# Order of VectorE's work at the end: the scores of batches 0 and 1 ahead of the expert rows of batches 2 and 3

## The chip, the core and the metric

The kernel runs on one core of a Trainium2 chip. The metric is the device time of one execution in microseconds, lower is better. A core has TensorE (PE in the profile), VectorE (DVE), ScalarE (ACT), GpSimd (POOL) and SyncE (SP, which issues transfers), each with its own list of instructions, and they meet through semaphores.

## What is computed

Two layers over 4 batches of 512 tokens, width 128, each layer an attention on a context of 77 rows and then a feed-forward part, both on layer-normed input and added to x:

```
x = x + L0_xattn(layernorm(x), ctx)   # 16 heads
x = x + L0_ffn(layernorm(x))          # 8 experts of 128x512, the best 2 for each token
x = x + L1_xattn(layernorm(x), ctx)   # one head: softmax(q k^T / sqrt(128)) v
x = x + L1_ffn(layernorm(x))          # base matrix plus LoRA, gated by a softmax over 8 experts
```

The change lies where the second line ends and the third and fourth are computed.

## The kernel before

The first attention and the experts (39 tiles of 128 token rows, gathered, computed, and scattered to the tensor expert_rows by GpSimd) fill the first 300 us. Then a last part follows, here called the end, in which each batch b (4 tiles of 128 tokens, 128 columns) goes through a chain over all engines. Each engine follows a list of its own, written out by hand: PE_END (line 103), ACT_END (line 105) and DVE_END (line 106). An engine takes the entries of its list strictly as they stand, and each entry starts with waits on semaphores. The entries, in the order in which one batch goes through them:

- c (DVE, `combine`, line 1259): waits for the transferred expert rows, adds the two weighted expert rows to X (8 instructions, for batch 3 only 4, as GpSimd does the other half at lines 544 and 548), then layer norm statistics at lines 807 and 810 (`norm_stats`).
- POOL (`scale_and_offset`, lines 427 to 437) makes scale and offset of the statistics, in batch order. For batch 3 it makes the scale alone (`rstd_of`).
- n (`norm3`): ACT normalizes X into XN for batches 0 to 2 (line 767), DVE for batch 3 (`n3`, line 817).
- x (PE, an integer 0 to 3 in PE_END: `part`, line 1790): transposes XN into a PSUM bank, ps_T. ACT copies it out to TF (line 749, the same integer in ACT_END).
- s on PE (`scores1`, line 1805): the scores, into PSUM bank ps_A0 or ps_A1.
- s on DVE (`scores1`, lines 1277 to 1280): waits for `sc_filled`, which PE's s raises; adds the key bias, takes the row maximum, scales it.
- e (ACT, line 754): the exponentials, 4 per batch, which wait for DVE's s (`negmax1_done`).
- p (PE, integers 4 to 7, ACT's copies likewise) and v (PE, line 1814): transposes of the probabilities, and the product with the values.
- a (DVE, `attend1`, lines 1285 and 1287): adds the attention to X, then statistics again. From there m (norm), y (transposes), b (line 1828), g, o, z, l (line 1836) and f (line 1324, the result) are the last feed-forward part.

Of PE's list, what matters is the order 0, eight filler matmuls of line 1845 whose result nobody reads, 1, s0, 2, s1, 3, s2, 4 (p0), s3, 5 (p1), v0. The scores of batch 0 thus follow the transposes of batch 1, and those of batch 1 the transposes of batch 2. Of ACT's list: n0, 0, n1, 1, n2, 2, e0, 3, e1, 4, e2.

Of the kernel before, what the change touches and what calls it, by code (L numbers as in the profile page):

```python
# [94 lines left out]
def a_job(kind, b, n):  # L95
# [7 lines left out]
PE_END = [0, 1, "s0", 2, "s1", 3, "s2", 4, "s3", 5, "v0", 6, "v1", 7, "v2", 8, "v3", 9, "b0", 10, "b1",  # L103
          11, "l0", "b2", 12, 13, "b3", "l1", 14, "l2", 15, "l3"]
ACT_END = ["n0", 0, "n1", 1, "n2", 2, "e0", 3, "e1", 4, "e2", 5, "e3", 6, 7, "m0", 8, "m1", 9, "m2", "g0", 10, "g1", 11, 12, "g2", 13, "g3", 14, 15]
DVE_END = ["c0", "c1", "c2", "c3", "s0", "n3", "s1", "s2", "s3", "a0", "a1", "a2",
           "a3", "g0", "m3", "o0", "g1", "o1", "f0", "g2", "o2", "g3", "o3", "f1", "f2", "f3"]
WARM, WARM_END = 16, 8

# [27 lines left out]
def xattn_moe_xattn_lora_kernel(nc, x, early, plain, rows, tables, select, mask_t, pad_t, w_gate, w_up, w_down, out):  # L137
    with ExitStack() as stack:
# [654 lines left out]
        def _(dve):  # L793
# [525 lines left out]
            def finish(b):  # L1319
                dve.wait_ge(lora_filled, b + 1)  # L1320
                dve.wait_ge(pool_x, B + b + 1)
                for n in range(2):
# [5 lines left out]
                    "f": finish}  # L1328
            for what in DVE_END:
                todo[what[0]](int(what[1]))  # L1330
# [582 lines left out]
```

## Time and profile before

| | |
|---|---|
| median of 3 runs | 363.3 us (359.9 to 367.64) |
| profiled execution | 361.21 us, span 359.4 us |
| busy PE, DVE, ACT, POOL | 82%, 54%, 41%, 44% of the span |
| granted TensorE clock, mean | 0.92 |
| start of DVE's first c | 300.43 us |
| start of the last f | 355.92 us |

The span is from the first to the last instruction. Busy shares are averages over stages that are very different: up to 300 us TensorE sets the pace, and in the end the batches pass from engine to engine. All times in rows are microseconds from the start of the span.

### The profile page before, as it was taken

Reading aid. Unit: us, or ns where it says so; the run is one execution under the profiler, and the core shown is the slowest. Engines: PE = TensorE matmul, PEld = TensorE weight load, DVE = VectorE, ACT = ScalarE, POOL = GpSimd, SP = SyncE. Lnnn points to the kernel's source line nnn. Section 1 sums busy time; section 2 is a strip of 40 time slices with the busy share of each in tenths; the row PEclk is TensorE's granted clock in tenths of the full one; section 3 lists DMA queues with packets and bytes.
Section 4 is the critical chain, followed back from the end, with each engine's and each line's share of the span. In section 5 each row is a group of like instructions: output and inputs, shape, how many; then the busy total and the mean of one; then the engine's idle time right before and its main releaser. Section 6 shows DMA issues by size and latency. Waiting matters only on the chain.

```text
span 359.4 us, 5927 instructions
## 1 busy us (share of the span) xinstructions
PE 295.9 (82%) x1868; PEld 244.7 (68%) x1869; DVE 192.9 (54%) x660; ACT 148.1 (41%) x313; POOL 158.6 (44%) x179
## 2 busy tenths in 40 slices
PE   2788998889899999988898599999999960575594
PEld 2455786778678879867784498888778850374483
DVE  4885476735355666269743233333333325978844
ACT  3424256432643341643622235444444530595321
POOL 5760149726235000622717455656656343716600
PEclk9989699999899996999999989999999996698658
DMA  6930002620300300200201111111112108000013
GB/s 156 282 130 2 0 0 86 175 93 0 89 1 3 88 2 0 58 25 16 59 16 44 29 39 37 44 44 37 44 37 47 32 31 232 1 2 1 2 29 88
DMA packets 21034, 18.88 MB, mean 53 GB/s; under 512 B 2279, under 2 KB 17383, under 8 KB 21012
## 3 DMA queue, kind: packets, MB, share of 16 engines
q1 hardware_dynamic: 18516, 13.48, 13.1%
q0 software_dynamic: 2496, 5.12, 5.3%
q8 instruction: 12, 0.20, 0.2%
q14 instruction: 10, 0.08, 0.1%
HBM read 13.94 MB, written 4.65 MB: 52 GB/s over the span
## 4 chain that ended last, share of the span: by engine, by line
PE 62%; DVE 17%; issue 5%; ACT 5%; POOL 3%; DMA 3%; another core or an unknown queue 3%; SPq 0%; DVEq 0%; ACTq 0%
PE ps_acc L1566 9%; PE ps_acc L1442 8%; PE ps_acc L1577 4%; PE ps_A L1337 4%; PE ps_A L1396 3%; PE ps_B L1421 3%; PE ps_A L1339 2%; PE ps_A L1338 2%; PE ps_B L1339 2%; PE ps_B L1337 2%; PE ps_B L1338 2%; PE ps_B L1429 2%; DVE sb_negmax L878 2%; PE ps_B L1422 2%
## 5 line engine op out<-in xcount | busy, mean ns | idle before, releaser
L512 POOL DMA_INDIRECT expert_rows<-sb_work,sb_didx x39 | 38.5, 986 | 45.7 <-DVE sb_work L1183 39.5
L505 POOL DMA_INDIRECT sb_work<-normed_rows,sb_gidx x39 | 37.7, 968 | 22.7 <-issue 9.4
L1176 DVE TENSOR_TENSOR sb_work<-sb_work,ps_B 128x512 f32<-128x512 f32 x39 | 26.7, 686 | 38.1 <-PE ps_B L1339 21.1
L616 ACT ACTIVATE sb_probs<-ps_B 124x512 f32<-124x512 f32 (+1 forms) x40 | 23.9, 596 | 53.7 <-PE ps_B L1429 53.4
L1442 PEld LDWEIGHTS ps_acc<-sb_vblk,sb_probs 124*128 124x128 f32 (+1 forms) x320 | 43.0, 204 | 1.8 <-issue 0.3
L878 DVE TENSOR_REDUCE sb_negmax<-ps_A 128x4 f32<-128x308 f32 x64 | 28.2, 472 | 28.0 <-PE ps_A L1397 27.8
L1566 PE MATMUL ps_acc<-sb_down_w,sb_TF 128*128 x312 | 42.7, 281 | 0.1
L698 ACT ACTIVATE sb_work<-ps_A 128x512 f32<-128x512 f32 x39 | 23.3, 598 | 46.4 <-PE ps_A L1339 33.9
L1442 PE MATMUL ps_acc<-sb_vblk,sb_probs 124*128 124x27 f32 (+1 forms) x320 | 41.5, 272 | 0.1
L1566 PEld LDWEIGHTS ps_acc<-sb_down_w,sb_TF 128*128 128x128 f32 x312 | 38.7, 195 | 1.3 <-issue 1.0
L434 POOL TENSOR_SCALAR sb_offset<-sb_mv 128x4 f32<-128x4 f32 x13 | 3.1, 239 | 69.9 <-DVE sb_mv L810 69.6
L706 ACT ACTIVATE sb_TF<-ps_acc 128x512 f32<-128x512 f32 x39 | 23.3, 597 | 21.1 <-PE ps_acc L1577 16.6
L1396 PE MATMUL ps_A<-sb_kq_hi,sb_QA 128*128 128x308 f32 x64 | 25.9, 443 | 6.2 <-DVE sb_negmax L878 3.7
L487 POOL TENSOR_TENSOR sb_gate_up_w<-sb_work,sb_gate_up_w 128x1024 fp32r<-128x1024 f32 x8 | 19.6, 2469 | 23.4 <-ACT sb_gate_up_w L623 23.2
L1183 DVE COPY sb_work<-ps_acc 128x128 f32<-128x128 f32 x39 | 11.3, 290 | 31.2 <-PE ps_acc L1566 25.6
L1337 PE MATMUL ps_A<-sb_gate_up_w,sb_T_hi 128*128 x39 | 19.2, 494 | 9.7 <-DVE sb_T_lo L1167 9.0
L1577 PE MATMUL ps_acc<-sb_pl,sb_work 128*128 128x128 f32 x156 | 24.3, 279 | 2.3 <-DVE sb_work L1183 2.2
L1790 PE MATMUL ps_T<-sb_pl,sb_XN 128*128 128x128 f32 x32 | 6.8, 352 | 20.8 <-ACT sb_XN L767 20.8
L1577 PEld LDWEIGHTS ps_acc<-sb_pl,sb_work 128*128 128x128 f32 x156 | 18.1, 143 | 8.2 <-issue 3.4
L1396 PEld LDWEIGHTS ps_A<-sb_kq_hi,sb_QA 128*128 128x128 f32 x64 | 13.3, 208 | 11.4 <-DVE sb_negmax L878 6.6
L1397 PE MATMUL ps_A<-sb_sel,sb_Z 128*128 128x308 bf16 x64 | 20.4, 324 | 0.0
L1421 PE MATMUL ps_B<-sb_QA,sb_kq_hi 128*124 128x512 f32 (+1 forms) x40 | 19.5, 488 | 1.0 <-ACT sb_probs L616 1.0
(299 smaller groups left out, 646.5 us busy)
## 6 DMA issues: line engine op xcount, KB each, us to landing
sb_work<-in_w_gate SPq DMA_DIRECT2D x8, 256.0 KB, 6.3
sb_work<-in_w_up SPq DMA_DIRECT2D x8, 256.0 KB, 3.3
sb_down_w<-in_w_down SPq DMA_DIRECT2D x8, 256.0 KB, 3.8
sb_work<-expert_rows SPq DMA_DIRECT2D x8, 256.0 KB, 4.7
sb_X<-in_x SPq DMA_DIRECT2D x4, 256.0 KB, 5.7
normed_rows<-sb_XN SPq DMA_DIRECT2D x4, 256.0 KB
out<-sb_X SPq DMA_DIRECT2D x4, 256.0 KB, 2.3
sb_work<-normed_rows,sb_gidx POOLq DMA_INDIRECT x39
```

What stands on the lines that cost most here:

```text
L505: pool.indirect_dma_start(out=G[:, n, :], out_offset=None, in_=normed_d[0:TOK // 2, :] if s < EARLY else normed_d, in_offset=bass.Indirect ...
L512: pool.indirect_dma_start(out=expert_d, out_offset=bass.IndirectOffsetOnAxis(ap=didx[:, s:s + 1], axis=0), in_=Y[:, n, :], in_offset=None) ...
L616: act.activation(probs[0:rows_of(c), n % 3, :], ringB[n % 2][0:rows_of(c), :], ACT.Exp, scale=DK ** -0.5).then_inc(exp_done, 1)
L698: act.activation(SG[:, u, :], ringA[u][:, :], ACT.Silu).then_inc(silu_done, 1)
L878: dve.tensor_reduce(negmax[:, t, h0:h0 + GH], ringA[job % 2][:, 0:GH * SK].rearrange("p (h k) -> p h k", k=SK), AX_X, ALU.max, negate=True ...
L1176: dve.tensor_tensor(HH[:, u, :], SG[:, u, :], ringB[u][:, :], ALU.mult).then_inc(h_done, 1)
L1337: pe.matmul(where_, lh, rh, start=start, stop=False, skip_group_check=True)
L1396: pe.matmul(o, QA[:, b % 2, half, t * P:(t + 1) * P], keys, start=True, stop=False)
L1421: pe.matmul(o, first, QA[:, u, half, :], start=True, stop=False, skip_group_check=True)
L1442: ins = pe.matmul(accs[t // 2][:, a:a + 3 * OC], probs[0:m, n % 3, t * P:(t + 1) * P], vblk[0:m, b, c, :], start=(c == 0 and t % 2 == 0), ...
L1566: ins = pe.matmul(accs[u][:, 0:D], TF[:, 1 + u, c * P:(c + 1) * P], down_w[:, bass.ds(e * FF + c * P, P)], start=(c == 0), stop=(c == FC - 1))
L1577: ins = pe.transpose(accs[u][:, c * P:(c + 1) * P], HH[:, u, c * P:(c + 1) * P], ident)
```

## The change

One line of the list of VectorE is changed:

```
-DVE_END = ["c0", "c1", "c2", "c3", "s0", "n3", "s1", "s2", "s3", "a0", "a1", "a2",
+DVE_END = ["c0", "c1", "s0", "c2", "s1", "c3", "n3", "s2", "s3", "a0", "a1", "a2",
            "a3", "g0", "m3", "o0", "g1", "o1", "f0", "g2", "o2", "g3", "o3", "f1", "f2", "f3"]
```

No instruction is added or removed, and the lists of the other engines stay. On VectorE, before the change, from the end of c1 (BN_AGGR is its last instruction) on; ps_A0 holds the scores of batches 0 and 2, ps_A1 those of 1 and 3:

```order
L810 BN_AGGR sb_mv<-sb_stats 128x2 x4
L1259 SCALAR_TENSOR_TENSOR sb_X<-sb_work,sb_wts,sb_X 128x128 x8
L807 BN_STATS sb_stats<-sb_X 128x6 x4
L810 BN_AGGR sb_mv<-sb_stats 128x2 x4
L1259 SCALAR_TENSOR_TENSOR sb_X<-sb_work,sb_wts,sb_X 128x128 x4
L807 BN_STATS sb_stats<-sb_X 128x6 x4
L810 BN_AGGR sb_mv<-sb_stats 128x2 x4
L1277 TENSOR_TENSOR sb_probs<-ps_A0,sb_bias1 128x4x77
L1279 TENSOR_REDUCE sb_nm1<-sb_probs 128x4
L1280 TENSOR_SCALAR sb_nm1<-sb_nm1 128x4
L817 TENSOR_SCALAR sb_XN<-sb_X,sb_mv,sb_rstd 128x128 x4
L1277 TENSOR_TENSOR sb_probs<-ps_A1,sb_bias1 128x4x77
```

And from the same place after the change, up to c3's first instructions:

```order
L810 BN_AGGR sb_mv<-sb_stats 128x2 x4
L1277 TENSOR_TENSOR sb_probs<-ps_A0,sb_bias1 128x4x77
L1279 TENSOR_REDUCE sb_nm1<-sb_probs 128x4
L1280 TENSOR_SCALAR sb_nm1<-sb_nm1 128x4
L1259 SCALAR_TENSOR_TENSOR sb_X<-sb_work,sb_wts,sb_X 128x128 x8
L807 BN_STATS sb_stats<-sb_X 128x6 x4
L810 BN_AGGR sb_mv<-sb_stats 128x2 x4
L1277 TENSOR_TENSOR sb_probs<-ps_A1,sb_bias1 128x4x77
L1279 TENSOR_REDUCE sb_nm1<-sb_probs 128x4
L1280 TENSOR_SCALAR sb_nm1<-sb_nm1 128x4
L1259 SCALAR_TENSOR_TENSOR sb_X<-sb_work,sb_wts,sb_X 128x128 x4
```

s0 moved ahead of c2, s1 ahead of c3, and n3 now follows s1. TensorE's list at this place, the same before and after (ps_T0 and ps_T1 take the transposes in turn, the last row is s2):

```order
L1790 MATMUL ps_T1<-sb_pl,sb_XN 128x128 x4
L1805 MATMUL ps_A0<-sb_second_w,sb_TF 128x78 x4
L1790 MATMUL ps_T0<-sb_pl,sb_XN 128x128 x4
L1805 MATMUL ps_A1<-sb_second_w,sb_TF 128x78 x4
L1790 MATMUL ps_T1<-sb_pl,sb_XN 128x128 x4
L1805 MATMUL ps_A0<-sb_second_w,sb_TF 128x78 x4
```

These are the transposes of batch 1, s0, the transposes of batch 2, s1, the transposes of batch 3, s2: nothing moved here.

## Rows read from the trace of the kernel before

**Rows 1.** Busy time in two stretches: length, engines, PEclk, DMA share, GB/s

```profile
300.43:314.10 13.67, 5.29 (x24) 3.30 (x24) 13.22 (x60) 4.55 (x11) 9.65 (x17) 0.57 0.38 100
314.10:359.40 45.30, 29.95 (x176) 26.02 (x176) 29.39 (x124) 20.26 (x66) 12.61 (x20) 0.78 0.08 24
```

**Rows 2.** The chain that ended last: start, us, what; 304 to 322 us

```profile
304.10 1.06 DVE sb_X L1259 x4
...
307.64 1.57 DVE sb_X L1259 x4
...
311.70 0.08 issue
...
315.63 0.14 issue
...
320.38 0.63 PE ps_T L1790 x4
...
321.97 0.19 DVE sb_sum L1285
```

**Rows 3.** Timeline of DVE: start, us, engine, line, operation, [idle before <-releaser]

```profile
313.65 0.38 DVE L810 BATCH_NORM_AGGREGATE sb_mv<-sb_stats 128x2 f32<-128x6 f32 x4
314.10 0.48 DVE L1277 TENSOR_TENSOR sb_probs<-ps_A,sb_bias 128x308 f32<-128x308 f32 x1
...
315.12 0.17 DVE L1280 TENSOR_SCALAR sb_nm<-sb_nm 128x4 f32<-128x4 f32 x1
315.58 1.12 DVE L817 TENSOR_SCALAR sb_XN<-sb_X,sb_mv,sb_rstd 128x128 f32<-128x128 f32 x4 [0.28 <-POOL sb_rstd L428]
317.29 0.48 DVE L1277 TENSOR_TENSOR sb_probs<-ps_A,sb_bias 128x308 f32<-128x308 f32 x1 [0.59 <-PE ps_A L1805]
```

**Rows 4.** Timeline of PE, 308 to 314 us

```profile
308.77 1.11 PE L1790 MATMUL ps_T<-sb_pl,sb_XN 128*128 128x128 f32 x4 [15.31 <-ACT sb_XN L767]
309.68 3.10 PE L1845 MATMUL ps_B<-sb_sel,sb_tab 128*128 128x512 bf16 x8
312.61 0.60 PE L1790 MATMUL ps_T<-sb_pl,sb_XN 128*128 128x128 f32 x4
313.05 1.01 PE L1805 MATMUL ps_A<-sb_second_w,sb_TF 128*128 128x78 f32 x8
```

**Rows 5.** Timeline of ACT, n0, copy 0 and copy 3

```profile
307.07 1.65 ACT L767 ACTIVATE sb_XN<-sb_X,sb_offset,sb_rstd 128x128 f32<-128x128 f32 x4 [13.38 <-POOL sb_offset L437]
309.92 0.60 ACT L749 ACTIVATE sb_TF<-ps_T 128x512 f32<-128x512 f32 x1 [1.20 <-PE ps_T L1790]
...
318.30 0.58 ACT L749 ACTIVATE sb_TF<-ps_T 128x512 f32<-128x512 f32 x1
```

**Rows 6.** Timeline of POOL, while DVE ran c2

```profile
307.00 1.26 POOL L548 TENSOR_TENSOR sb_X<-sb_X,sb_work 128x512 f32<-128x512 f32 x1
```

**Rows 7.** Stretches between changes of the granted clock, columns as in rows 1

```profile
293.50:298.40 4.90, 0.00 (x0) 0.00 (x0) 0.93 (x4) 0.19 (x1) 1.45 (x2) 1.00 0.18 55
298.50:312.00 13.50, 3.23 (x10) 1.75 (x11) 11.26 (x50) 3.73 (x9) 7.99 (x14) 0.50 0.54 143
...
329.20:335.90 6.70, 5.59 (x25) 5.00 (x24) 4.35 (x22) 4.26 (x10) 5.21 (x8) 0.50 0.01 2
...
339.50:349.50 10.00, 8.43 (x34) 7.30 (x35) 4.98 (x29) 2.13 (x5) 0.05 (x1) 0.50 0.09 26
349.70:356.00 6.30, 4.82 (x35) 3.70 (x33) 3.30 (x16) 1.41 (x3) 0.00 (x0) 1.00 0.27 76
```

**Rows 8.** Timeline of PE, matmuls of lines 1828 and 1836 at either clock

```profile
335.75 1.27 PE L1828 MATMUL ps_A<-sb_pl,sb_TF 128*128 128x144 f32 x8
...
342.11 2.07 PE L1836 MATMUL ps_acc<-sb_second_w,sb_TF 64*128 64x128 f32 x8 [0.68 <-ACT sb_TF L749]
344.11 2.29 PE L1828 MATMUL ps_B<-sb_pl,sb_TF 128*128 128x144 f32 x8
...
349.94 1.16 PE L1836 MATMUL ps_A<-sb_second_w,sb_TF 64*128 64x128 f32 x8
```

## The prediction, made before the changed kernel ran

> **What bounds the end now.** I read the stretches first, then the chain of waits, then each engine's timeline. From 300.43 to 314.10 us VectorE is busy 13.22 of 13.67 us and TensorE 5.29 [rows 1]: here VectorE, with c0 to c3, is the bound. From 314.10 on no engine is full, and the chain of waits goes from engine to engine. In that chain [rows 2] the reader should see that the step which counts is c2, not s0: c2 ends at 311.70, GpSimd and ScalarE normalize batch 2, TensorE starts its transposes at 315.63 + 0.14 = 315.77, and ScalarE does e0 and e1 only behind that; the transposes of batch 1's probabilities follow at 320.38. VectorE's timeline [rows 3] has s0 at 314.10, right behind c3, whose last instruction ends at 313.65 + 0.38 = 314.03. TensorE's [rows 4] has PE's s0 from 313.05 to 314.06. So the scores of batch 0 come 0.04 us before VectorE asks for them. They had no chance to lie about: there is no waiting result that an earlier s0 could pick up.
>
> **What the change does, step by step.** The work is the same, so only the waits are to be priced.
>
> *Wait 1, s0 in front of c2.* c1 ends at 307.64, where c2 starts now [rows 2]. PE's s0 needs, in its own list, the transposes of batch 0 (308.77), eight fillers (309.68 to 312.78) and the transposes of batch 1 (312.61) [rows 4]. None of these depends on c2 or c3, so s0 ends at 314.06 as before, and VectorE stands still from 307.64 to 314.10, or 6.46 us. s0 takes 315.12 + 0.17 - 314.10 = 1.19 us [rows 3] and ends at 315.29, exactly when it ended before, so nobody gets anything earlier. Behind it are queued c2, s1, c3 and n3. c2 then costs what c1 cost, 307.64 - 304.10 = 3.54 us [rows 2], against 4.06 now; I give back the 0.5 us because c2 ran beside GpSimd's addition of line 548 (307.00 to 308.26) [rows 6], and then GpSimd will be idle, waiting for c2. c2 ends at 315.29 + 3.54 = 318.83 instead of 311.70: **7.1 us late**.
>
> *Wait 2, s1 in front of c3.* PE's s1 stands behind the transposes of batch 2, and these need c2. From c2's end to DVE's s1 the trace has 317.29 - 311.70 = 5.59 us [rows 2, 3] through GpSimd, n2, transposes and PE's s1. Before, c3 and s0 lay in that gap. Now VectorE has nothing there. s1 starts at 318.83 + 5.59 = 324.42 and ends 1.19 later at 325.61. c3 takes 314.03 - 311.70 = 2.33, to 327.94. GpSimd's scale and n3 take from 314.03 to 315.58 + 1.12 = 316.70, so 2.67 [rows 3], to 330.61. Then 0.14 of issue as in [rows 2] and 0.60 for the transposes as at 312.61 [rows 4], and ScalarE can copy batch 3's at 331.35. Before, that copy began at 318.30 [rows 5], held by e0. The copy stands in front of e1 in ScalarE's list, e1 in front of p1, and p1 at 320.38 is in the chain. So p1 and v0, a0 and all behind them move by 331.35 - 318.30 = **13.1 us** (7.1 of wait 1 and 6.0 more of wait 2). e0 and s0 are ready early and help nobody, since e1 waits for the copy; s2 and s3 are hidden beside e1 and e2 as before, and the loads of expert rows are long in. The list behind a0 is unchanged and hangs on a0.
>
> *The clock.* The granted clock stayed at 1.00 (2.4 GHz) in the idle 293.50 to 298.40 and then was 0.50 (1.2 GHz) to 312.0, with TensorE idle up to 308.77 [rows 4, 7]. In the new order TensorE is idle from 314.06 to about 323, near 9 us, and again some 5 us before the transposes of batch 3. So I expect 1.2 GHz for the transposes of batch 2 and 3 and PE's s1. A set of four transposes takes 1.11 against 0.60 [rows 4], +0.5 each. PE's s1 at the low clock is not in the trace. From below it costs nothing extra, from above twice its 1.01. The same shapes at either clock are 2.29 to 1.27 and 2.07 to 1.16 [rows 8], a factor of 1.8, so I take +0.8. Behind the transposes of batch 3 stand s2, p0 and s3 before p1: 1.01 + 0.60 + 1.01 = 2.6 us at full clock, about what copy 3 and e1 take beside them, and 2.1 more at the low one; p1 and v0 would add 0.5 + 0.8. That is 0 to 3.4; the clock came back 3.3 us after TensorE restarted at 308.77, but 9 us after 340.4 [rows 7], so I take 1.2, as if it came back after p0. Sum: 0.5 + 0.8 + 0.5 + 1.2 = **3.0 us**, with bounds 0 and 5.2.
>
> The Trainium skill, page TensorE: Matmul & The Clock Gate, section Part 1, has a clock that is halved by default and released only by sustained activity. That rule speaks against any order that leaves TensorE waiting; by it the 3.0 us are due, and by [rows 7] they are too except at the very start of an idle stretch. Were it void here, the sum would be 13.1 instead of 16.1.
>
> **Sum.** The profiled execution took 361.21 us, 1.8 more than its span. 361.21 + 13.1 + 3.0 = 377.3. The median of the runs shown is 2.1 higher, by which it would be 379.4. I put the prediction between, at **378 us**.
>
> **Rivals.**
>
> *The clock costs nothing in the new gaps.* 361.2 + 13.1 = 374.3 us. For it speaks that the idle stretch from 293.50 to 298.40 was still granted 1.00. Against it, with TensorE idle further on, the row from 298.50 has 0.50 [rows 7]. Chance 0.12.
>
> *The clock comes out better behind a0.* Two stretches ran at 0.50 before, with 5.59 and 8.43 us of PE busy [rows 7]. Everything there moves in time, and the clock may fall otherwise. At the factor 1.8 the most to be had is 14.02 x 0.44 = 6.2 us, so 377.3 - 6.2 = 371.1. Against it, the idle gaps which preceded them stay. Chance 0.12.
>
> *It comes out worse behind a0.* The last 6.3 us ran at full clock with 4.82 us of PE busy [rows 7]; at half, 3.9 us more: 381.2, and 383.4 with the upper bound above. Chance 0.16.
>
> *The scores of batch 0 are there when VectorE asks (the rival on the other side, not slower).* The place is 307.64. If wait 1 vanished, s0 would cost 1.19 and c2 would end at 312.37, 0.7 late, and with wait 2 left copy 3 could start 6.6 us later than before: 367.8, within 2% of the median. It decides that way if PE's s0 is done by about 308.3 us. Against it, n0 on ScalarE begins only at 307.07 and copy 0, which s0 reads, runs 309.92 to 310.52 [rows 5], so even without fillers and transposes of batch 1 it could not be done before 311. Chance 0.03. The Trainium skill, page Perfetto Trace Analysis, section Tensor Engine Instruction, calls VectorE a strict FIFO; by that rule c2 can't pass the waiting s0 either.
>
> **How the numbers follow.** The forecast, both waits with 2 to 5 us of slow clock and the rest as before, has 0.54 and its own range is 375 to 381. Something not thought of has 0.03. The range of 8 in 10 takes in the full-clock case and most of the two clock cases behind a0: 371.5 to 383.5. About 2% (7.3 us) is what a measurement of this kernel can tell from no change, as its three runs lie between 359.9 and 367.64. Slower by more needs over 370.6 us: 0.94. Within 2%: 0.05, the scores-ready case and the edge of the better clock. Faster: 0.01.
>
> **What would show it.** Wait 1: VectorE idle for about 6.5 us from about 307.6 before its first L1277, released by PE's L1805. Wait 2: idle again for 5.6 us or a little more before the second L1277. GpSimd's L434 for batch 2 about 7 us later than 311.78. The clock row: 0.50 at the transposes of batches 2 and 3. The first L1285 near 338 instead of 321.97 [rows 2]. I would be wrong if the first L1277 came before c2 without a stall, if copy 3 began before 328, or if the stretch from the first L1285 to the end were not within a few us of its 37.4 before (359.4 - 322.0).

## The result, and the profile after the change

The changed kernel takes 378.84 us (median of 10 runs, 374.61 to 389.16) against 362.15 us for the kernel before in the same comparison (10 runs, 356.29 to 372.91): ratio 1.0496, 95% interval 1.0419 to 1.0573. It is slower, by about 17 us; the prediction was 378 us. The ratio compares only executions of each kernel in its faster state, since in some of them the granted clock is lower and the time longer, and so it is not the quotient of the two medians.

The profiled execution took 373.82 us with a span of 371.9 us. It reached the first L1259 (start of c0) at 297.72 us instead of 300.43. The program up to there is the same, so this difference of 2.71 us belongs to the execution, not to the change. All distances from here on are therefore counted from the first L1259 of the same trace. From there to the end of the span it is 371.9 - 297.72 = 74.18 us, against 359.4 - 300.43 = 58.97 before: 15.21 us more. That is at the lower edge of what the interval of the ratio allows (15.2 to 20.8 us).

VectorE after the change, from its timeline (start, us, engine, line, operation, [idle before <-releaser]), beside [rows 3]:

```profile
304.92 0.38 DVE L810 BATCH_NORM_AGGREGATE sb_mv<-sb_stats 128x2 f32<-128x6 f32 x4
311.22 0.48 DVE L1277 TENSOR_TENSOR sb_probs<-ps_A,sb_bias 128x308 f32<-128x308 f32 x1 [5.92 <-PE ps_A L1805]
...
312.32 2.31 DVE L1259 SCALAR_TENSOR_TENSOR sb_X<-sb_work,sb_wts,sb_X 128x128 f32<-128x128 f32 x8
...
315.57 0.38 DVE L810 BATCH_NORM_AGGREGATE sb_mv<-sb_stats 128x2 f32<-128x6 f32 x4
322.59 0.48 DVE L1277 TENSOR_TENSOR sb_probs<-ps_A,sb_bias 128x308 f32<-128x308 f32 x1 [6.65 <-PE ps_A L1805]
...
327.70 1.11 DVE L817 TENSOR_SCALAR sb_XN<-sb_X,sb_mv,sb_rstd 128x128 f32<-128x128 f32 x4 [1.55 <-POOL sb_rstd L428]
331.71 0.48 DVE L1277 TENSOR_TENSOR sb_probs<-ps_A,sb_bias 128x308 f32<-128x308 f32 x1 [2.90 <-PE ps_A L1805]
...
334.97 0.18 DVE L1285 RECIPROCAL sb_sum<-sb_sum 128x4 f32<-128x4 f32 x1
```

Read the brackets: VectorE stands still 5.92 us ahead of s0 and 6.65 us ahead of s1, each time until TensorE's L1805. In [rows 3] the longest of these waits was 0.59 us. What happens to those that wait for VectorE is in the timelines of GpSimd and ScalarE; the first row is batch 2's offset (at 311.78 before), the second is copy 3 (at 318.30 in [rows 5]):

```profile
316.03 0.23 POOL L434 TENSOR_SCALAR sb_offset<-sb_mv 128x4 f32<-128x4 f32 x1 [8.40 <-DVE sb_mv L810]
```

```profile
330.08 0.60 ACT L749 ACTIVATE sb_TF<-ps_T 128x512 f32<-128x512 f32 x1 [7.16 <-PE ps_T L1790]
```

TensorE's timeline, beside [rows 4]. Rows 1 and 2 are batch 1's transposes and s0; then batch 2's transposes and s1, batch 3's and s2, and s3:

```profile
309.73 0.60 PE L1790 MATMUL ps_T<-sb_pl,sb_XN 128*128 128x128 f32 x4
310.17 1.01 PE L1805 MATMUL ps_A<-sb_second_w,sb_TF 128*128 128x78 f32 x8
319.84 1.09 PE L1790 MATMUL ps_T<-sb_pl,sb_XN 128*128 128x128 f32 x4 [8.66 <-ACT sb_XN L767]
320.72 1.83 PE L1805 MATMUL ps_A<-sb_second_w,sb_TF 128*128 128x78 f32 x8
328.96 1.09 PE L1790 MATMUL ps_T<-sb_pl,sb_XN 128*128 128x128 f32 x4 [6.41 <-DVE sb_XN L817]
329.84 1.83 PE L1805 MATMUL ps_A<-sb_second_w,sb_TF 128*128 128x78 f32 x8
...
332.32 1.28 PE L1805 MATMUL ps_A<-sb_second_w,sb_TF 128*128 128x78 f32 x8
```

The same shape takes 1.01 us at 310.17 and 1.83 at 320.72. Four stretches of the trace (columns as in [rows 1]; PEclk is the third number from the end) go with it: 2.4 GHz is granted (1.00) where s0 runs, 1.2 GHz (0.50) behind each gap, and the full clock again from v0 on. That the clock is the reason is tested below (keep_clock):

```profile
310.00:314.00 4.00, 1.19 (x12) 1.03 (x9) 2.67 (x9) 0.60 (x1) 0.00 (x0) 1.00 0.00 0
316.00:320.00 4.00, 0.16 (x1) 0.19 (x2) 0.00 (x0) 1.65 (x4) 1.70 (x4) 0.50 0.00 0
...
328.00:332.00 4.00, 3.04 (x15) 3.07 (x16) 1.10 (x5) 1.92 (x9) 0.00 (x0) 0.50 0.01 2
334.00:338.00 4.00, 3.12 (x27) 2.76 (x26) 3.65 (x19) 3.45 (x15) 0.24 (x1) 1.00 0.00 0
```

The path in distances, each from the first L1259 of its own trace (us):

| | before | after | later by |
|---|---|---|---|
| c2 done | 11.27 | 18.23 | 6.96 |
| copy 3 begins | 17.87 | 32.36 | 14.49 |
| first L1285 (a0) | 21.54 | 37.25 | 15.71 |
| end of span | 58.97 | 74.18 | 15.21 |

Behind a0 nothing is lost: 36.93 us to the end, 37.43 before.

### The profile page after: what moved, and what is told of

Read it like the earlier page. It is cut to its first block, busy times and chain, and to the rows that moved or that the text cites. A ratio compares the mean times of both kernels' runs of the same rounds, so it can differ in the third digit from the quotient of the medians.

```text
span 371.9 us, 5927 instructions
## 1 busy us (share of the span) xinstructions
PE 295.1 (79%) x1868; PEld 244.4 (66%) x1869; DVE 192.3 (52%) x660; ACT 147.9 (40%) x313; POOL 157.7 (42%) x179
## 4 chain that ended last, share of the span: by engine, by line
PE 63%; DVE 15%; issue 5%; ACT 5%; POOL 5%; DMA 3%; another core or an unknown queue 2%; SPq 0%; DVEq 0%; ACTq 0%; POOLq 0%
PE ps_acc L1566 10%; PE ps_acc L1442 7%; PE ps_acc L1577 4%; PE ps_A L1337 4%; PE ps_T L1790 3%; PE ps_B L1421 3%; PE ps_A L1339 3%; PE ps_A L1338 3%; PE ps_B L1337 2%; PE ps_B L1339 2%; PE ps_B L1338 2%; PE ps_B L1429 2%; PE ps_A L1396 2%; PE ps_B L1422 2%
## 5 line engine op out<-in xcount | busy, mean ns | idle before, releaser
L1442 PEld LDWEIGHTS ps_acc<-sb_vblk,sb_probs 124*128 124x128 f32 (+1 forms) x320 | 41.7, 198 | 1.8 <-issue 0.2
L1442 PE MATMUL ps_acc<-sb_vblk,sb_probs 124*128 124x27 f32 (+1 forms) x320 | 40.4, 268 | 0.1
L1790 PE MATMUL ps_T<-sb_pl,sb_XN 128*128 128x128 f32 x32 | 8.0, 397 | 33.9 <-ACT sb_XN L767 27.5
L1396 PE MATMUL ps_A<-sb_kq_hi,sb_QA 128*128 128x308 f32 x64 | 24.0, 415 | 6.4 <-DVE sb_negmax L878 4.5
L1790 PEld LDWEIGHTS ps_T<-sb_pl,sb_XN 128*128 128x128 f32 x32 | 5.6, 206 | 35.3 <-issue 19.7
L1396 PEld LDWEIGHTS ps_A<-sb_kq_hi,sb_QA 128*128 128x128 f32 x64 | 12.3, 192 | 11.1 <-DVE sb_negmax L878 7.2
```

What stands on the lines that cost most here:

```text
L1396: pe.matmul(o, QA[:, b % 2, half, t * P:(t + 1) * P], keys, start=True, stop=False)
L1442: ins = pe.matmul(accs[t // 2][:, a:a + 3 * OC], probs[0:m, n % 3, t * P:(t + 1) * P], vblk[0:m, b, c, :], start=(c == 0 and t % 2 == 0), ...
L1790: ins = pe.transpose((T0, T1)[n % 2][0:src.shape[1], t * P:(t + 1) * P], src, ident)
```

## The experiments

Two numbers of each trace are used: the **distance** from the first L1259 to the first L1285, and the **rest** from there to the end of the span. They leave out the part before 300 us, which differs from execution to execution. A third, **s0**, says how far behind the first L1259 VectorE's s0 (the first L1277) begins. Up to that point nothing differs on TensorE between the kernels, except where its list is edited ahead of s0 (pe_s0_early, pe_both_early), and still s0 comes between 13.50 and 14.42 us. Wherever s0 stands ahead of c2 or of s1 and c3, as in the change and its halves, this scatter of 0.9 us goes straight into the distance. Where three numbers stand in a row, they are the ratio of the times to the kernel before and its 95% interval.

| kernel | s0 | distance | rest | ratio |
|---|---|---|---|---|
| before | 13.67 | 21.54 | 37.43 | 1 |
| the change | 13.50 | 37.25 | 36.93 | 1.0496 (1.0419 to 1.0573) |
| s0_only | 14.22 | 31.50 | 36.86 | 1.032 (1.0227 to 1.0412) |
| s1_only | 13.91 | 30.40 | 36.88 | 1.0209 (1.0111 to 1.0307) |
| pe_s1_early | 13.64 | 32.40 | 37.43 | 1.0292 (1.0199 to 1.0385) |
| pe_s0_early | 12.16 | 37.05 | 36.90 | 1.043 (1.0339 to 1.0521) |
| pe_both_early | 12.72 | 32.43 | 37.44 | 1.0282 (1.0165 to 1.0399) |
| keep_clock | 14.33 | 35.19 | 38.06 | not formed |
| keep_clock_again | 13.92 | 34.79 | 38.03 | 1.0457 (1.0376 to 1.0537) |
| s0_only_clock | 13.96 | 28.98 | 36.12 | 1.0197 (1.0111 to 1.0282) |
| s1_only_clock | 14.42 | 28.08 | 37.69 | 1.0177 (1.0107 to 1.0247) |
| e_early | 13.81 | 21.40 | 36.10 | 1.0039 (1.0 to 1.0077) |
| tail_clock | 14.39 | 21.72 | 33.98 | 0.9933 (0.9892 to 0.9974) |
| tail_and_e | 13.88 | 21.53 | 32.92 | 0.9873 (0.9828 to 0.9918) |

**Half of the change: s0 alone ahead**

```
-DVE_END = ["c0", "c1", "s0", "c2", "s1", "c3", "n3", "s2", ...
+DVE_END = ["c0", "c1", "s0", "c2", "c3", "n3", "s1", "s2", ...
```

> VectorE's list: c0, c1, s0, c2, c3, n3, s1, s2 (half of the change: s0 ahead of c2, s1 left behind c3 and n3). Measure: the distance from the first L1259 to the first L1285 in the trace, 21.54 us before, 37.25 after. My theory (two waits in a row, each set by TensorE's list, and a slow clock behind them): wait 1 stays, c2 ends about 7 us late, but c3 and n3 fit into the time in which VectorE otherwise waited for s1, so the distance is 29 to 31 us, about 8.5 more than before. Rival (s0's wait carries the whole loss, s1's was hidden): 36 us or more. Rival (s1's wait carries it): under 24 us.

VectorE's timeline, first c0, s0 with its wait, s1, a0:

```profile
302.14 2.31 DVE L1259 SCALAR_TENSOR_TENSOR sb_X<-sb_work,sb_wts,sb_X 128x128 f32<-128x128 f32 x8 [6.25 <-DMA sb_work<-expert_rows]
...
316.36 0.48 DVE L1277 TENSOR_TENSOR sb_probs<-ps_A,sb_bias 128x308 f32<-128x308 f32 x1 [7.04 <-PE ps_A L1805]
...
327.91 0.48 DVE L1277 TENSOR_TENSOR sb_probs<-ps_A,sb_bias 128x308 f32<-128x308 f32 x1 [1.82 <-PE ps_A L1805]
...
333.64 0.18 DVE L1285 RECIPROCAL sb_sum<-sb_sum 128x4 f32<-128x4 f32 x1
```

Measured 31.50, so 9.96 over before and half a us above my range. The wait for s0 stays (7.04 us), that for s1 shrinks from 6.65 to 1.82, as c3 and n3 now run while batch 2 is on its way. s0 began 14.22 us behind c0 here and 13.50 after the change; these 0.72 us alone lift the distance out of my range. Both rivals fall: neither wait carries the whole loss.

**The other half: s1 alone ahead**

```
-DVE_END = ["c0", "c1", "s0", "c2", "s1", "c3", "n3", "s2", ...
+DVE_END = ["c0", "c1", "c2", "s0", "s1", "c3", "n3", "s2", ...
```

> VectorE's list: c0, c1, c2, s0, s1, c3, n3, s2 (c2 at once behind c1, s1 ahead of c3). Theory: VectorE waits some 2.4 us for s0, s1 ends about 18 us behind the first L1259, c3 and n3 end about 23, TensorE is idle over 6 us and falls to 1.2 GHz, copy 3 begins at about 24.4 and the distance to the first L1285 is 28 to 30 us, about 7.8 more than before; with the distance of s0_only the two surpluses add up to that of the change (15.7) within 1 us. At full clock it would be 27.6. Rival (wait 1 carries the loss): under 24 us.

```profile
302.12 2.35 DVE L1259 SCALAR_TENSOR_TENSOR sb_X<-sb_work,sb_wts,sb_X 128x128 f32<-128x128 f32 x8 [5.90 <-DMA sb_work<-expert_rows]
...
316.03 0.48 DVE L1277 TENSOR_TENSOR sb_probs<-ps_A,sb_bias 128x308 f32<-128x308 f32 x1 [2.91 <-PE ps_A L1805]
...
318.97 0.48 DVE L1277 TENSOR_TENSOR sb_probs<-ps_A,sb_bias 128x308 f32<-128x308 f32 x1 [1.75 <-PE ps_A L1805]
...
332.52 0.18 DVE L1285 RECIPROCAL sb_sum<-sb_sum 128x4 f32<-128x4 f32 x1 [0.77 <-PE ps_B L1814]
```

Measured 30.40, 8.86 over before, again above the range, and again s0 came later than after the change (13.91 us). The claim that the two surpluses add up to the change's 15.71 within 1 us failed: 9.96 + 8.86 = 18.82, which is 3.1 too much. My next theory was that each half contains the slow clock once and so does the whole; the two kernels with _clock below test it.

**Why VectorE waits for s1: TensorE's own list.** To the changed kernel:

```
-PE_END = [0, 1, "s0", 2, "s1", 3, "s2", ...
+PE_END = [0, 1, "s0", "s1", 2, 3, "s2", ...
```

> The changed kernel with one more edit: TensorE's list 0, 1, s0, s1, 2, 3, s2, so that s1 stands ahead of the transposes of batch 2. Theory: wait 2 exists only because TensorE has s1 behind these transposes; now the second L1277 follows c2 at once, c3 and n3 follow, copy 3 begins about 25.7 us behind the first L1259, and the distance to the first L1285 falls from 37.25 to 30 to 31 us; the first L1277 still waits about 6 us. Rival (the wait for s1 is not set by the order on TensorE, or the time comes back elsewhere): 35 us or more.

```profile
302.37 2.54 DVE L1259 SCALAR_TENSOR_TENSOR sb_X<-sb_work,sb_wts,sb_X 128x128 f32<-128x128 f32 x8 [6.25 <-DMA sb_work<-expert_rows]
...
320.65 0.44 DVE L1277 TENSOR_TENSOR sb_probs<-ps_A,sb_bias 128x308 f32<-128x308 f32 x1
...
334.77 0.18 DVE L1285 RECIPROCAL sb_sum<-sb_sum 128x4 f32<-128x4 f32 x1 [1.37 <-PE ps_B L1814]
```

The second L1277 has no bracket any more: the wait is gone, and copy 3 began at 328.10, 25.73 us behind c0, as expected (25.7). That shows the mechanism of wait 2. But the distance is 32.40 and not 30 to 31, since from copy 3 to a0 it took 6.67 us (before 3.67, after the change 4.89), with TensorE at 1.2 GHz longer than in the changed kernel (v0 took 1.92 us instead of 1.06).

**Can TensorE deliver s0 in time?** To the changed kernel, s0 ahead of fillers and batch 1's transposes:

```
-PE_END = [0, 1, "s0", 2, "s1", 3, "s2", ...
+PE_END = [0, "s0", 1, 2, "s1", 3, "s2", ...
```

> The changed kernel with TensorE's list 0, s0, fillers, 1, 2, s1: s0 ahead of the fillers and of the transposes of batch 1, all else kept. Theory: wait 1 ends when TensorE's s0 ends, so the first L1277 comes about 12.0 us behind the first L1259 instead of 13.50, and the whole 1.5 us reach the first L1285: 35.7 instead of 37.25. It can't come earlier, since copy 0 ends only at about 10.1 and s0 runs at 1.2 GHz there. Rival (s0's arrival isn't what ends wait 1, or it is given back at s1): 37 or more.

```profile
303.55 2.34 DVE L1259 SCALAR_TENSOR_TENSOR sb_X<-sb_work,sb_wts,sb_X 128x128 f32<-128x128 f32 x8 [5.94 <-DMA sb_work<-expert_rows]
...
315.71 0.48 DVE L1277 TENSOR_TENSOR sb_probs<-ps_A,sb_bias 128x308 f32<-128x308 f32 x1 [4.95 <-PE ps_A L1805]
...
340.60 0.18 DVE L1285 RECIPROCAL sb_sum<-sb_sum 128x4 f32<-128x4 f32 x1 [0.74 <-PE ps_B L1814]
```

The first half came true: s0 at 12.16 (expected 12.0), and copy 3, at 334.57, stood 31.02 us behind c0, 1.34 earlier than after the change. The second half didn't: a0 came at 37.05, the number I had given the rival. Between copy 3 and a0 it took 6.03 us instead of 4.89, and TensorE's timeline shows where, s3 (to compare with 1.28 at 332.32 above):

```profile
336.80 1.83 PE L1805 MATMUL ps_A<-sb_second_w,sb_TF 128*128 128x78 f32 x8
```

So an entry that was 1.3 us earlier was nearly all eaten by a full clock that came back later.

**Both scores early on TensorE**

```
-PE_END = [0, 1, "s0", 2, "s1", 3, "s2", ...
+PE_END = [0, "s0", 1, "s1", 2, 3, "s2", ...
```

> The changed kernel with TensorE's list 0, s0, fillers, 1, s1, 2, 3, s2: both s0 and s1 early. Theory: wait 1 shrinks by 1.5 us and wait 2 vanishes; copy 3 begins about 24.2 us behind the first L1259 (25.73 with s1 early alone, 17.87 before) and the first L1285 follows at 28.5 to 31.5, according to the clock behind copy 3. So even the best place on TensorE leaves the changed order of VectorE 7 us or more behind the kernel before (21.54), as copy 0 isn't done when c1 ends. Rival (with both scores early the change pays): 21.5 or less.

```profile
304.43 2.31 DVE L1259 SCALAR_TENSOR_TENSOR sb_X<-sb_work,sb_wts,sb_X 128x128 f32<-128x128 f32 x8 [5.85 <-DMA sb_work<-expert_rows]
...
317.15 0.48 DVE L1277 TENSOR_TENSOR sb_probs<-ps_A,sb_bias 128x308 f32<-128x308 f32 x1 [5.44 <-PE ps_A L1805]
...
322.70 0.48 DVE L1277 TENSOR_TENSOR sb_probs<-ps_A,sb_bias 128x308 f32<-128x308 f32 x1 [0.83 <-PE ps_A L1805]
...
336.86 0.18 DVE L1285 RECIPROCAL sb_sum<-sb_sum 128x4 f32<-128x4 f32 x1 [1.37 <-PE ps_B L1814]
```

32.43 lies outside my 28.5 to 31.5 and is no better than s1 early alone. I had missed that s1 then stands behind s0, the fillers and a new wait for copy 1 (0.83 us on VectorE). But the question is answered: even here VectorE waits 5.44 us for s0, and a0 comes 10.9 us later than before. An s0 in front of c2 can't be rescued by TensorE's list, because TensorE reads copy 0 for it: in this trace copy 0 ended 10.64 us behind c0, and VectorE was done with c1 at 7.28.

**The clock, taken out.** To the changed kernel, fillers of the kind of line 1845 in the two gaps:

```
+                for n in range({"s0": 34, "s1": 24}.get(what, 0)):
+                    pe.matmul(ringB[1][:, :], tab[:, ON:ON + P], sel[:, 0:512], start=True, stop=True)
```

> The changed kernel with 34 filler matmuls of the kind of line 1845 behind s0 in TensorE's list and 24 behind s1. Theory: the granted clock stays at 1.00 from s0 to the last s, the transposes of batches 2 and 3 take 0.6 and PE's s1 1.0 instead of 1.83, the idle time of VectorE before the second L1277 falls from 6.65 to about 5.5, and the distance from the first L1259 to the first L1285 falls from 37.25 to about 34.5 (13.1 above before). Rival (clock costs nothing there, or the fillers end too late): 37 us or more.

```profile
326.20 0.63 PE L1790 MATMUL ps_T<-sb_pl,sb_XN 128*128 128x128 f32 x4 [1.32 <-ACT sb_XN L767]
326.66 1.01 PE L1805 MATMUL ps_A<-sb_second_w,sb_TF 128*128 128x78 f32 x8
```

```profile
303.25 2.34 DVE L1259 SCALAR_TENSOR_TENSOR sb_X<-sb_work,sb_wts,sb_X 128x128 f32<-128x128 f32 x8 [5.90 <-DMA sb_work<-expert_rows]
...
317.58 0.48 DVE L1277 TENSOR_TENSOR sb_probs<-ps_A,sb_bias 128x308 f32<-128x308 f32 x1 [7.12 <-PE ps_A L1805]
...
327.71 0.48 DVE L1277 TENSOR_TENSOR sb_probs<-ps_A,sb_bias 128x308 f32<-128x308 f32 x1 [5.41 <-PE ps_A L1805]
...
338.44 0.18 DVE L1285 RECIPROCAL sb_sum<-sb_sum 128x4 f32<-128x4 f32 x1 [0.36 <-PE ps_B L1814]
```

Transposes at 0.63 instead of 1.09 and s1 at 1.01 instead of 1.83 (rows 1 and 2), the wait for s1 at 5.41 instead of 6.65, and the distance 2.06 us shorter. But the row of s0 shows that this understates the clock. s0 began 14.33 us behind c0, 0.83 later than after the change, and the fillers can't be the cause, as they stand behind s0. It is the slow clock ahead of s0: in the last 5.20 us before s0 the mean granted clock was 0.71 after the change and 0.55 here. From s0 to a0 it took 23.75 us after the change (311.22 to 334.97) and 20.86 here (317.58 to 338.44): the two slow stretches behind s0 cost 2.89 us. The four times, however, lay between 375.25 and 392.03, so the kernel was run again in more rounds.

> keep_clock unchanged, in more rounds, since its first four times lay between 375.25 and 392.03 although its profiled stretch from the first L1259 to the first L1285 was 2.06 us shorter than the change's (35.19 against 37.25). Theory: the stretch comes out at 35.0 to 35.4 again, and the ratio to the kernel before lies about 0.6% under the change's 1.0496, near 1.044. Rival (the fillers cost somewhere else what they save, so that only the stretch is shorter): 1.05 or more.

The distance was 34.79, a little under the range. Its s0 came 13.92 us behind c0, and from there to a0 it took 20.87 us, the 20.86 of the first execution again. This profiled execution took 390.04 us as a whole, since it lost 12 us before c0, and the stretch from s0 to a0 is the same even so. The ratio was 1.0457, near the 1.044 of the theory; its interval also holds the change's 1.0496, so the time alone doesn't decide. The rest is 38.06 and 38.03 in the two, 1.1 us more than after the change. So a part of the 2.9 us is lost again behind a0, which is part of what the rival said. It isn't a fixed price of the fillers: in the two halves below the rest fell by 0.74 us with them in one and rose by 0.81 in the other.

**The halves at full clock.** s0_only with 34 fillers behind s0, and s1_only with 24 behind s1, by the loop above.

> s0_only with 34 filler matmuls behind s0 on TensorE. s0_only came out at 31.50 and s1_only at 30.40 from the first L1259 to the first L1285, 9.96 and 8.86 above before, 3.1 more together than the change's 15.71. My explanation: each contains the slow clock once, the change contains it once too. Then at full clock the two surpluses add up to the 13.65 of keep_clock: this one is expected at 28.7 to 29.3 (7.5 above before). If the surplus stays above 9, the waits themselves overlap and my explanation falls.

> s1_only with 24 filler matmuls behind s1 on TensorE. Expected 27.2 to 27.8 from the first L1259 to the first L1285 (6.0 above before), and together with s0_only_clock 13.5 above before, as keep_clock's 13.65. If it stays near 30.4, the clock isn't what made the two surpluses too large.

28.98 and 28.08 (the latter 0.3 above its range), so 7.44 and 6.54 over before: together 13.98, against 13.65 for both at full clock. The gap of 3.1 us in the sum has shrunk to 0.3. Counted from s0 to a0, the fillers took away 2.26 us in s0_only (17.28 to 15.02), 2.83 in s1_only (16.49 to 13.66) and 2.89 in the change: the slow clock stands once in each. In s1_only and its clocked twin s1 followed s0 by 2.94 us both times, so there too s0's arrival is on the path. With s0 put at 13.67, where it was before, the surpluses at full clock are 7.15 and 5.79, together 12.94, and 12.99 for both edits at once. So at full clock the two waits simply add up.

**Edits in the other direction.** If a stalled entry in front of ready work is the fault, can anything that is ready be taken earlier? To the kernel before:

```
-PE_END = [0, 1, "s0", 2, "s1", 3, "s2", ...
+PE_END = [0, 1, "s0", "s1", 2, 3, "s2", ...
-ACT_END = ["n0", 0, "n1", 1, "n2", 2, "e0", 3, "e1", 4, "e2", ...
+ACT_END = ["n0", 0, "n1", 1, "n2", "e0", 2, "e1", 3, 4, "e2", ...
-DVE_END = ["c0", "c1", "c2", "c3", "s0", "n3", "s1", "s2", ...
+DVE_END = ["c0", "c1", "c2", "c3", "s0", "s1", "n3", "s2", ...
```

> An edit of the kernel before in the opposite sense, c2 and c3 kept at once behind c1, and nothing put in front of a wait: TensorE 0, fillers, 1, s0, s1, 2, 3; VectorE c0, c1, c2, c3, s0, s1, n3, s2; ScalarE n2, e0, 2, e1, 3, 4, e2. Theory: each entry is taken where its input is already there, e0 fills ScalarE's gap before copy 2, e1 goes ahead of copy 3, so p1 and v0 come about 0.8 us earlier: 20.5 to 21.0 from the first L1259 to the first L1285 against 21.54. Rival (no slack to be had, or a new wait): 21.5 or more. In the time of the whole kernel 0.8 us can't be told from no change.

21.40 against 21.54: a miss, no gain worth the name. n3 began at 317.30 with c0 at 301.30, so 16.00 us behind c0 instead of 15.15, since s1 stood in front of it. These 0.85 us are about what e1 was to gain; that they cancel is read from the two numbers, not tried by itself. And then the clock, in the kernel before, where [rows 7] had two slow stretches behind a0:

```
+                if what == "b1":
+                    pe.wait_ge(ln_stats, 4 * B)
+                for n in range({"v2": 9, "b1": 12}.get(what, 0)):
+                    pe.matmul((accs if what == "v2" else ringB)[0][:, :], tab[:, ON:ON + P], sel[:, 0:512], start=True, stop=True)
```

> The kernel before with 9 filler matmuls on TensorE behind v2 (into ps_acc0, which is free there) and 12 behind b1 (into ps_B0, with a wait for the statistics of all a entries, as b2 has). Theory: the slow clock behind idle gaps is worth several us in the kernel before too: the granted clock stays at 1.00 from 312 us to the end, and the stretch from the first L1285 to the end of the span falls from 37.4 to 33 to 34.5. The measured time falls by 3 to 4 us. Rival (the fillers' own time takes it back, or the clock falls in other gaps): 36.5 or more, no change in time.

> The edits of e_early and of tail_clock together. Theory: both add up, 20.5 to 21.0 from the first L1259 to the first L1285 and 33 to 34.5 from there to the end, 4 to 5 us (over 1%) faster than before. Rival: no faster than before.

TensorE's timeline of tail_clock, the second set of fillers and the l0 and b2 behind it, to hold against 2.07 and 2.29 in [rows 8]:

```profile
334.46 2.75 PE L1853 MATMUL ps_B<-sb_sel,sb_tab 128*128 128x512 bf16 x12
...
339.21 1.16 PE L1836 MATMUL ps_acc<-sb_second_w,sb_TF 64*128 64x128 f32 x8 [0.68 <-ACT sb_TF L749]
340.29 1.25 PE L1828 MATMUL ps_B<-sb_pl,sb_TF 128*128 128x144 f32 x8
```

In tail_clock the rest fell from 37.43 to 33.98 us, as expected, and the time to 0.9933, about 2.4 us, less than the 3 to 4 expected. The clock still dropped once, between the fillers, where I had said 1.00 throughout: transposes at 329.62 took 1.09 us and line 1828 behind them 2.13. In tail_and_e two stretches behind a0 show it at 1.00 throughout (columns as before):

```profile
324.00:332.00 8.00, 5.90 (x41) 4.21 (x39) 7.01 (x37) 4.89 (x13) 6.15 (x13) 1.00 0.01 3
332.00:346.00 14.00, 10.83 (x72) 8.07 (x72) 10.82 (x46) 4.04 (x12) 4.84 (x5) 1.00 0.07 19
```

Its rest is 32.92 us and its ratio 0.9873 (0.9828 to 0.9918), faster than both kernels: 355.06 us, against 359.77 for the kernel before in the same comparison. Its distance was expected at 20.5 to 21.0 and is 21.53, so the gain isn't e_early's intended one. That it beats tail_clock isn't shown either, as their intervals overlap. Whether the changed lists help by where the gaps fall, or the clock's phase was merely kinder in that execution, wasn't tried.

## Why the prediction was right, point by point

- **Wait 1** (forecast: 6.46 us of standing still, c2 7.1 us late). Measured 5.92, as s0 came 13.50 us behind c0 instead of 13.67 and c1 ended a little later, and c2 6.96 late. c2 itself, once free of GpSimd's addition, took 3.54 us, as c1's row had said. Six of the traces bear out why it had taken 4.06: with line 548 of GpSimd running 0.7 us beside them, c2's eight additions took 2.81 and 2.80 us (before, tail_and_e), with 0.4 us 2.50 and 2.49 (e_early, s1_only_clock), and with under 0.1 us 2.28 (s1_only, tail_clock). pe_s0_early shows that TensorE's s0 ends this wait.
- **Wait 2** (forecast: 5.59 at full clock, 6.0 us more on the path). The idle time was 6.65, which is 5.59 with the slow transposes and the slow s1 on top (5.41 with the clock kept). pe_s1_early took it away by one exchange on TensorE.
- **The two together** (forecast 13.1 at full clock, with s0 at 13.67). keep_clock measures 13.65 in one execution and 13.25 in the other, with s0 at 14.33 and 13.92. With s0 at 13.67 both give 13.0.
- **The clock** (forecast 3.0, bounds 0 and 5.2). The single prices were close: s1 1.83 instead of 1.01 (+0.8 forecast), transposes 1.09 instead of 0.60, and 4.89 - 3.67 = 1.22 between copy 3 and a0 (1.2 forecast). So was the sum: from s0 to a0 the fillers take away 2.89 and 2.88 us in the two executions, 1.7 of it up to copy 3 (1.8 forecast) and 1.2 behind. The Trainium skill's rule on a clock released by activity (TensorE: Matmul & The Clock Gate, Part 1) agrees with the 0.50 behind each gap.
- **Sum**: 16.1 forecast, 15.71 measured to a0 and 15.21 to the end. Of the 0.4 that 15.71 falls short, 0.17 is s0, which came that much earlier in this execution. The rivals in which the clock behind a0 comes out better or worse didn't occur: -0.5 us there. The absolute time of a0, forecast near 338, was 334.97, because that execution was 2.71 us earlier at c0 and the distance 0.4 shorter than forecast.
- **Where the choice of basis mattered**: I placed 378 between the profiled run's 377.3 and the median's 379.4; the profiled execution came at 373.82 and the median at 378.84. That 378 lies within 1 us of the median is partly luck, since the ten times lie between 374.61 and 389.16; the distances inside the trace are the better test.
- **The rival on the other side**, scores ready when asked: pe_both_early gave it the best place on TensorE tried here, and VectorE still waited 5.44 us for s0. Wherever s0 stood ahead of c2 in VectorE's list, c2 began only behind it.

What my picture lacked shows in the expectations of the experiments: five distances (s0_only, s1_only, pe_s1_early, pe_s0_early, pe_both_early) came 0.4 to 1.4 us above what I had said. I added up the slow clock from fixed prices, but how long it lasts depends on when the work comes, ahead of s0 too. In s0_only and s1_only the later s0 (0.72 and 0.41 us) accounts for the surplus. In pe_s1_early and pe_s0_early it is the full clock that came back late behind copy 3, and in pe_both_early the missed wait at s1 as well: copy 3 began 25.76 us behind c0 instead of 24.2.

## What to carry to other kernels

An entry may be put ahead of others on an in-order engine only if its input is already there when the engine gets to it. Look up the end of the producer against that moment, not against the place from which the entry is moved: here s0 was ready 0.04 us before it was used, so every step forward was waiting, and its consumer got nothing earlier. Check too whether the producer's list hangs on the very work that is pushed back; s1 did, and so the delay came twice, and TensorE's slow clock behind the two gaps added nearly 3 us more. Measure such edits from a common point inside the trace, since the part before it may scatter more than the edit moves; and if the point is still ahead of a scatter, as c0 was here, move it to the last event that the edit leaves alone.

## What the runs showed that I hadn't expected

Most of the scatter between executions lies in the first 300 us, and in the one pair looked at it goes with the granted clock. The same kernel (keep_clock) reached the first L1259 at 303.25 us in an execution of 378.3 us and at 315.38 in one of 390.04, while its distances to a0 were 35.19 and 34.79. One stretch of each, from 100 to 150 us:

```profile
100.00:150.00 50.00, 48.48 (x349) 41.94 (x349) 27.61 (x118) 19.70 (x37) 11.30 (x13) 0.93 0.08 22
```

```profile
100.00:150.00 50.00, 48.79 (x273) 40.87 (x273) 24.46 (x99) 15.64 (x28) 7.71 (x7) 0.74 0.06 17
```

TensorE is busy in both, but with a mean clock of 0.93 and 0.74 it ran 349 and 273 matmuls. Why it is granted less with the same work stays open. The second surprise is that a gain on the path can vanish in the clock: 1.34 us at copy 3 of pe_s0_early had become 0.20 us at a0.
